# Layer norm before its power: epsilon and negated mean on VectorE instead of GpSimd

### What is the reference?

```python
h = jnp.maximum(_layernorm(x, axis=-1), 0.0)
# layer 0
inv_deg = 1.0 / (jnp.sum(adj, axis=1) + beta)
x = x + (inv_deg[:, None] * (adj @ h + beta[:, None] * h)) @ kernel + bias
h = jnp.maximum(_layernorm(x, axis=-1), 0.0)
# layer 1
messages = h @ W_msg + b_msg
q, k = messages @ W_q, messages @ W_k
gates = sigmoid(q @ k.T / scale + gate_bias) * adj * adj
updated = relu(concatenate([h, gates @ messages], axis=1) @ W_upd + b_upd)
out = (updated - mu) * rsqrt(var + 1e-5) * ln_gamma + ln_beta
x = x + out
```

### Which lines change?

The addition of epsilon to the variance and the negation of the mean move from GpSimd to VectorE, directly behind the statistics, for every layer norm (eight of the input, nine of the blocks, two of the output). They become two VectorE instructions behind a wait for the aggregated statistics, and the semaphore on which GpSimd waits is raised by the second of them. GpSimd keeps the power and the product that makes the shift. The output's two layer norms now make a negated mean too, which nothing reads. The semaphores `eps_added` and `mean_negated` go.

```diff
@@ layer_stats, VectorE @@
                 dve.wait_ge(bn_done, n + 1)
                 for k in range(len(parts)):
                     i = dve.bn_aggr(ln[1][:, k, :], ln[0][:, k, :])
-                i.then_inc(stats_ready, 1)
+                i.then_inc(means_ready, 1)
+                dve.wait_ge(means_ready, n + 1)
+                dve.tensor_scalar(ln[4], ln[1][:, :, 0], -1.0, None, ALU.mult)
+                dve.tensor_scalar(ln[2], ln[1][:, :, 1], LN_EPS, None, ALU.add).then_inc(stats_ready, 1)
@@ GpSimd @@
-            def inv_std(n, ln, shifted):
-                rows_n = ln[2].shape[1]
+            def inv_std(n, ln):
                 pool.wait_ge(stats_ready, n + 1)
-                pool.tensor_scalar(ln[2], ln[1][:, :, 1], LN_EPS, None, ALU.add).then_inc(eps_added, 1)
-                if shifted:
-                    pool.tensor_scalar(ln[4], ln[1][:, :, 0], -1.0, None, ALU.mult).then_inc(mean_negated, 1)
-                pool.wait_ge(eps_added, n + 1)
-                pool.tensor_tensor(ln[3], ln[2], minus_half[:, 0:rows_n], ALU.pow).then_inc(rstd_ready, 1)
+                pool.tensor_tensor(ln[3], ln[2], minus_half[:, 0:ln[2].shape[1]], ALU.pow).then_inc(rstd_ready, 1)
 
             def normaliser(n, ln):
-                inv_std(n, ln, True)
+                inv_std(n, ln)
                 pool.wait_ge(rstd_ready, n + 1)
-                pool.wait_ge(mean_negated, n + 1)
                 pool.tensor_tensor(ln[4], ln[4], ln[3], ALU.mult).then_inc(shift_ready, 1)
...
             for half in range(2):
-                inv_std(LN_END + half, ln_half(half), False)
+                inv_std(LN_END + half, ln_half(half))
```

More of the change, by code:

```diff
@@ L195, in gnn_kernel @@
         stats_ready = sem("stats_ready")
-        eps_added = sem("eps_added")
-        mean_negated = sem("mean_negated")
+        means_ready = sem("means_ready")
         rstd_ready = sem("rstd_ready")
```

### What did one profiled run look like?

The page is one execution under the profiler, slowest core; times in us unless marked ns, Lnnn a source line. Parts: engine busy times, 40 slices in busy tenths (PEclk is TensorE's granted clock), DMA queues, the critical chain, the costliest instruction groups (busy, mean ns, idle before and its releaser), DMA issues.

```text
span 316.9 us, 3725 instructions; the slowest of 8 cores (311.5 to 316.9 us)
## 1 busy us (share of the span) xinstructions
PE 290.2 (92%) x1185; PEld 200.6 (63%) x1185; DVE 249.8 (79%) x373; ACT 194.6 (61%) x288; POOL 243.1 (77%) x166
## 2 busy tenths in 40 slices
PE   7699889769997899999998999999999999999991
PEld 6343345537685657886686658765786668866551
DVE  1486964897989986998878986999699877994734
ACT  4355531563869564796449755896479645974631
POOL 2565860797899999997999979997999999960302
PEclk9979999979999999999999999999999999999997
DMA  7999999878599746999399929997599929950000
GB/s 166 265 394 228 343 299 352 291 265 278 190 333 382 255 157 181 300 351 363 66 274 345 388 122 228 331 349 289 161 304 369 344 75 292 337 241 0 2 0 33
DMA packets 13411, 78.76 MB, mean 249 GB/s; under 512 B 1616, under 2 KB 2256, under 8 KB 4944
## 3 DMA queue, kind: packets, MB, share of 16 engines
q1 hardware_dynamic: 11520, 72.23, 67.5%
q10 hardware_dynamic: 1872, 6.31, 7.1%
HBM read 78.27 MB, written 0.26 MB: 248 GB/s over the span
## 4 chain that ended last, share of the span: by engine, by line
PE 50%; DMA 17%; POOL 17%; DVE 7%; ACT 3%; SPq 2%; issue 2%; POOLq 0%; DVEq 0%; ACTq 0%
POOL tile_lo L1018 13%; DMA adj<-in_adj_t 10%; PE agg_ps L392 8%; PE gate_agg_ps L496 8%; PE agg_ps L388 7%; PE agg_ps L389 7%; DMA x<-in_x 7%; PE agg_ps L405 6%; DVE deg_ps L829 3%; ACT tile_hi L629 2%; DVE tile_lo L840 2%; PE scr L451 2%; PE logit_ps L388 2%; PE logit_ps L392 1%; PE logit_ps L389 1%
## 5 line engine op out<-in xcount | busy, mean ns | idle before, releaser
L1018 POOL TENSOR_TENSOR tile_lo<-adj,tile_hi 128x1024 fp32r<-128x1024 f32 x72 | 186.4, 2618 | 23.5 <-ACT tile_hi L629 23.3
L829 DVE TENSOR_TENSOR deg_ps<-deg_ps,adj 128x1024 f32<-128x1024 f32 x112 | 137.4, 1227 | 10.5 <-DMA adj<-in_adj_t 6.0
L629 ACT ACTIVATE tile_hi<-adj 128x1024 fp32r<-128x1024 f32 x92 | 95.5, 1054 | 43.4 <-DMA adj<-in_adj_t 22.9
L392 PE MATMUL agg_ps<-tile_lo,h_hi 128*128 128x512 f32 x184 | 73.4, 399 | 8.9 <-POOL tile_lo L1018 8.9
L388 PE MATMUL agg_ps<-tile_hi,h_hi 128*128 128x512 f32 x184 | 77.1, 419 | 0.7 <-ACT tile_hi L629 0.7
L405 PE MATMUL agg_ps<-adj,msg 128*128 128x512 f32 x144 | 67.7, 613 | 5.2 <-DMA adj<-in_adj_t 5.2
L389 PE MATMUL agg_ps<-tile_hi,h_lo 128*128 128x512 f32 x184 | 72.0, 391 | 0.0
L405 PEld LDWEIGHTS agg_ps<-adj,msg 128*128 128x128 f32 x144 | 27.4, 197 | 36.6 <-issue 28.3
L392 PEld LDWEIGHTS agg_ps<-tile_lo,h_hi 128*128 128x128 f32 x184 | 34.7, 189 | 19.9 <-POOL tile_lo L1018 12.8
L840 DVE TENSOR_TENSOR tile_lo<-adj,tile_hi 128x1024 fp32r<-128x1024 f32 x20 | 40.1, 2005 | 2.2 <-ACT tile_hi L629 2.1
L388 PEld LDWEIGHTS agg_ps<-tile_hi,h_hi 128*128 128x128 f32 x184 | 34.8, 189 | 9.6 <-issue 3.7
(11 more groups left out here) (114 smaller groups left out, 350.3 us busy)
## 6 DMA issues: line engine op xcount, KB each, us to landing
adj<-in_adj_t SPq DMA_DIRECT2D x66, 1024.0 KB, 10.9
gate_adj<-in_adj_t ACTq DMA_DIRECT2D x12, 512.0 KB, 10.2
x<-in_x SPq DMA_DIRECT2D x8, 256.0 KB, 14.0
w_sb<-in_weights SPq DMA_DIRECT2D x1, 320.0 KB, 16.1
out<-node_a SPq DMA_DIRECT2D x2, 128.0 KB, 1.7
rows_sb<-in_rows SPq DMA_DIRECT2D x1, 192.5 KB, 12.5
rows_sb<-in_rows SPq DMA_DIRECT2D x1, 64.0 KB, 16.6
w_sb<-in_weights SPq DMA_DIRECT2D x1, 64.0 KB, 15.5
```

What stands on the lines that cost most here:

```text
L392: return pe.matmul(dst, w_hi, m_lo, start=False, stop=stop)
L629: act.activation(tile_hi[:, tile_slot(unit), :, :], adj_unit(b, k), ACT.Copy).then_inc(hi_ready, 1)
L829: dve.tensor_tensor(deg_ps[:, :, :], deg_ps[:, :, :], here, ALU.add).then_inc(deg_added, 1)
L1018: pool.tensor_tensor(tile_lo[:, s, :, :], adj_unit(b, k), tile_hi[:, s, :, :].bitcast(F32), ALU.subtract).then_inc(lo_pool_ready, 1)
```

### How long did it take before?

| | before |
|---|---|
| time, median of 3 runs | 318.97 us |
| profiled execution, its time | 318.75 us |
| its span (slowest core, core 6) | 316.9 us |
| spans of the 8 cores | 311.5 to 316.9 us |
| TensorE busy | 290.2 us (92%) |
| VectorE busy | 249.8 us (79%) |
| GpSimd busy | 243.1 us (77%) |
| ScalarE busy | 194.6 us (61%) |
| chain that ended last | PE 50%, DMA 17%, POOL 17%, DVE 7%, ACT 3% |

### What did the forecast say?

The prediction took TensorE to bound most of the middle, GpSimd only stretches where low parts queue. Sum: 318.97 us, less 1.0 from the chain, plus 0.1, or 318.1 us, between 316.9 and 319.5 us.

### Faster or slower?

The edit cost 0.59% of the run time.

The kernel after takes 320.87 us (median of 20 runs, 318.54 to 323.77), the kernel before, timed beside it, 318.92 us (20 runs, 317.34 to 320.85). The ratio is 1.0059, with a 95% interval from 1.0035 to 1.0083: slower by 1.9 us. The ratio leaves out one run of the kernel after, the one of 323.77 us, which lay over 1.5% above its fastest.

What follows compares the result with a forecast made beforehand.

Steps and rivals of the forecast that it cites:

- TensorE bounds the middle, and its waiting for low parts, 8.9 us, is the ceiling of the gain.: Middle of the kernel: TensorE bounds most of it; a lighter GpSimd can return at most TensorE's 8.9 us waiting for low parts.
- GpSimd gives back about 0.6 us per norm, 0.3 us where it stands waiting for the statistics.: Blocks' normalisers on GpSimd: two operations fewer save about 0.6 us; block 1, where GpSimd awaits statistics, nets 0.3 us.
- The excess on the first small operation (1.09 us in place of 0.23) passes to the power.: GpSimd's normaliser in block 2: the excess is a delay meeting whichever small operation comes first, so the power takes it.
- VectorE's two operations cost at most 0.16 us each, and with the wait some 0.3 us per block.: VectorE behind the statistics: two small operations, at most 0.16 us each, partly overlapped, plus a wait: some 0.3 us.
- 1.5 us on the chain, 1.0 us of it kept.: Chain of waits through GpSimd's normaliser in three blocks of seven: 1.5 us saved, other slack and transfers taking a third or more.
- The tail adds 0.2 us, which the last block's halves about win back.: Tail: about 0.6 us more VectorE work uses up a 0.42 us wait, adding about 0.2 us; the last block's halves win about as much.
- the sum: Whole kernel: the forecast's addition, 318.97 - 1.0 + 0.1, giving 318.1 us.
- The strongest way to end slower: Every block: VectorE's 0.3 us delays low parts, degree sums and the ring's refill; 320.2 us with tail; slower by over 0.3%: 0.15.

### Why was the prediction wrong?

The main cause of the slowdown is a stall in one of nineteen layer norms. Behind block 1's statistics, in block 2, the moved VectorE operations are held until GpSimd ends its low part: the second of them took 2.43 to 2.45 us in place of 0.16 on three of the eight cores in the profiled execution. VectorE's gate product (the squared adjacency times the sigmoid of the logits) then comes too late for TensorE's next logits, which go into the PSUM that it reads; TensorE stands idle for 2.2 to 2.3 us at one stretch, and behind that its granted clock falls on most of the cores concerned (0.57 over 4 us, 1.7 us of work, on core 0). There block 2 took 2.7 us longer. The change made for this one norm alone gave a ratio of 1.0057, like the whole change (1.0059); the change for all norms but this one gave 0.9990.

- *TensorE bounds the middle, and its waiting for low parts, 8.9 us, is the ceiling of the gain.* The ceiling was not contradicted, but little came off it: in the mean of eight cores that waiting was 8.5 us before, 7.8 us after, and 8.0 us with the stall taken away. The loss is a wait of another kind, for the gate, which no core of the kernel before had in block 2.
- *GpSimd gives back about 0.6 us per norm, 0.3 us where it stands waiting for the statistics.* The second held: in block 0's norm the gap between GpSimd's low parts fell from 3.50 to 3.22 us. The first was too much. Over the norms of blocks 0 to 6 and all eight cores the mean gap fell from 2.82 to 2.51 us, 0.3 us per norm, and for block 2's norm it rose from 2.34 to 2.63 us. The product of the shift, 0.20 us where undisturbed, took 1.14 us in most of them; in the two looked at on core 0 (block 1's and block 6's) VectorE was making a low part beside it.
- *The excess on the first small operation (1.09 us in place of 0.23) passes to the power.* In block 1's norm it did on five of eight cores, with 2.0 us where 1.04 is undisturbed; on the three others it went to the product.
- *VectorE's two operations cost at most 0.16 us each, and with the wait some 0.3 us per block.* This is the step that failed. The price was the mean of a 128x4 operation with an input in PSUM, and was taken for one that reads and writes SBUF while GpSimd is in the middle of a 2.4 us low part. In the norms of blocks 3 to 6 the negation took 1.49, 1.77, 1.95 and 2.15 us in the mean of the eight cores; on core 0, the pair of block 1's norm moved the degree sum behind it away from the statistics by 2.7 us more. With tensor_reduce in place of tensor_scalar both took 0.15 to 0.16 us in every block, no core waited for the gate, and the ratio was 0.9987.
- *1.5 us on the chain, 1.0 us of it kept.* Not seen. Even without the stall (0.9987, 0.9963 to 1.0011) no gain came out that can be measured; up to 0.3% is left open.
- *The tail adds 0.2 us, which the last block's halves about win back.* From the final ReLU's start to the end of the last output operation it was 4.42 us before (310.27 to 314.69) and 4.49 us after (310.60 to 315.09): 0.1 us, on all eight cores. Taken together the two terms come to about nothing, where the sum carried 0.1 us.
- *The strongest way to end slower: VectorE, 0.3 us more in seven blocks, delays low parts, degree sums and the ring.* The right engine, the wrong route and the wrong size. Seven times 0.3 us and the tail would be 321.3 us; the 320.2 us given for it takes about half of that without a reason, and the measured 320.87 us lies between the two without bearing either out. TensorE's waiting for transfers did not grow (2.8 us in the mean of eight cores, before and after). One extra tensor_scalar behind the statistics of each block stalled 1.32 us in the mean on core 0 and made the kernel no slower (1.0009, 0.9988 to 1.0029), while the gap that GpSimd's norms of blocks 3 to 6 leave between its low parts got 0.5 us shorter each. What counts is where the delay meets a consumer without slack. On core 0 the gate of block 2 was ready 1.1 us before TensorE wanted it. In the kernel after, counted from the start of the block, it came 2.0 us later and TensorE wanted it 1.2 us sooner: together 3.2 us against 1.1 us of slack; the delays in the other blocks cost nothing that could be measured (0.9990 with all of them and without this one).

The Trainium skill, page "SBUF — State Buffer", section "Who interferes with whom", says that VectorE and GpSimd share a port pair, that a tensor_scalar in a two-port mode takes it and is fully blocked while a GpSimd instruction holds it, and that tensor_reduce on trn2 never contends. This case's traces agree: 2.45 us against 0.16 us for tensor_scalar, ending within 0.02 us of GpSimd's low part, and 0.15 to 0.16 us for tensor_reduce.

What stays open: whether the change outside the blocks costs anything (ratio 1.0025, 1.0003 to 1.0046 alone, yet 0.9990 together with six of the block norms), and what decides on a core whether the second operation gets through. In the kernel with the whole change it took 0.16 us in this norm on five cores and 2.43 to 2.45 us on three; a fourth core (5) waited for its gate although it had got through, behind a late transfer and a low part of VectorE's own that took 3.27 us. Such a late gate, 1.6 us, also stood on one core of the kernel with all norms but block 1's changed, and whether the change makes it likelier is not known. Why the clock fell on some cores with the wait and not on others is open too.

### What carries over to other kernels?

Before a small VectorE operation is put into a stream in which GpSimd works in long instructions, ask of its form, not of its size: a 512-element tensor_scalar between SBUF tiles can cost the rest of a GpSimd instruction, and a second one behind it a whole one. Then look for the first consumer behind VectorE with less slack than that delay, and look at all cores, since the slowest sets the time and only some may be hit. When the work of a shared stretch is taken off one engine, measure what that engine's gap becomes, not the operations' own times: here 0.3 us came back of 0.6. A repaired form that only takes the loss back shows the cause; it doesn't show that the move was worth making.

### What did the runs show of the hardware?

- A 128x4 tensor_scalar from SBUF to SBUF took 0.17 us with GpSimd idle (the input's norms and those of blocks 0 and 2) and up to 2.45 us with GpSimd in a low part. The batch-norm aggregation (0.16 us in the mean), the reciprocal (0.18 us, SBUF to SBUF as well) and tensor_reduce (0.16 us) in the same places did not stall.
- It goes the other way too: GpSimd's 128x4 power took 2.0 us in place of 1.0, and its product 1.14 us in place of 0.20, where VectorE made a low part.
- The profile counts such a stall as busy time. VectorE's busy share rose from 79% to 81%, new operations included, and none of its idle time after names GpSimd; only the operation's duration against the same shape elsewhere gives it away.
- An idle stretch of TensorE at full clock, 2.3 us on core 0 and 2.2 us on core 7, was followed by a granted clock of 0.57 over 4 us on core 0 and by 1.00 on core 7, in the same execution. On the cores where TensorE had waited 2.1 to 2.3 us for the gate, block 2 took 39.1 to 39.7 us without a fall of the clock (3 cores), 40.5 to 41.1 us with one (7 cores) and 42.5 us with a longer one (2 cores), in three kernels.
